# A third place for gathered features in the filtered-message stage of a graph network

### What does this kernel compute?

```python
filt = jax.nn.silu(rbf @ Wf1 + bf1) @ Wf2 + bf2      # made earlier in the kernel
msg = x[col] * filt
agg = jax.ops.segment_sum(msg, row, num_segments=x.shape[0])
```

### Which lines change?

The gathered features get a third place, in the region of x behind the third place of the records. All indices by step go from modulo two to modulo three, and the wait of a gather goes from the sum two steps back to the sum three steps back. To make room for the semaphore, the store of x's first rows counts on `w_more` instead of `x_out`.

```diff
         o_hg = o_pay + 2 * F_T * S_REC
-        hg = view(o_hg, LANES, 2 * F_T * D).rearrange("p (s j f) -> p s j f", s=2, j=F_T)
+        o_hg3 = o_x + 3 * PAIRS * LANES + F_T * S_REC
+        hg = [view(o_, LANES, F_T * D).rearrange("p (j f) -> p j f", j=F_T)
+              for o_ in (o_hg, o_hg + F_T * D, o_hg3)]
+        assert o_hg3 + F_T * D <= o_x + NT * D
...
-        feat_in = [sem(f"feat_in{n}") for n in range(2)]
+        feat_in = [sem(f"feat_in{n}") for n in range(3)]
...
-                sp.dma_start(by_node(t_x0)[a:b], xs0[a:b]).then_inc(s["x_out"], 16)
+                sp.dma_start(by_node(t_x0)[a:b], xs0[a:b]).then_inc(s["w_more"], 16)
...
-            sp.wait_ge(s["x_out"], 32)
+            sp.wait_ge(s["w_more"], 16 * len(W_MORE) + 32)
...
-                    if f >= 2 and j % TS_G == 0:
-                        pool.wait_ge(s["e_sum"], F_G * (f - 2) + j // TS_G + 1)
-                    G.indirect_dma_start(hg[:, f % 2, j, :], None, t_x1,
+                    if f >= 3 and j % TS_G == 0:
+                        pool.wait_ge(s["e_sum"], F_G * (f - 3) + j // TS_G + 1)
+                    G.indirect_dma_start(hg[f % 3][:, j, :], None, t_x1,
                                          bass.IndirectOffsetOnAxis(ap=pay_s[f % 3][:, j, S_IDX:S_IDX + 1].bitcast(I32),
-                                                                   axis=0)).then_inc(feat_in[f % 2], 16)
+                                                                   axis=0)).then_inc(feat_in[f % 3], 16)
...
-                        last = MM(sums_at(n), oh[:, f % 2, TS_G * g + j, :], hg[:, f % 2, TS_G * g + j, :],
+                        last = MM(sums_at(n), oh[:, f % 2, TS_G * g + j, :], hg[f % 3][:, TS_G * g + j, :],
                                   start=(j == 0), stop=(j == TS_G - 1))
...
-                    dve.wait_ge(feat_in[f % 2], 16 * F_T * (f // 2 + 1))
+                    dve.wait_ge(feat_in[f % 3], 16 * F_T * (f // 3 + 1))
                 cut = slice(TS_G * g, TS_G * (g + 1))
-                V.tensor_tensor(hg[:, f % 2, cut, :], hg[:, f % 2, cut, :], pay_s[f % 3][:, cut, 0:D], ALU.mult)\
+                V.tensor_tensor(hg[f % 3][:, cut, :], hg[f % 3][:, cut, :], pay_s[f % 3][:, cut, 0:D], ALU.mult)\
                     .then_inc(s["e_msg"], 1)
```

More of the change, by code:

```diff
@@ L518, in gnn_kernel @@
              gate_mm gate_act gate_blend gate_back gate_added
-             table_ready a_mm a_cp x_rest x_out""".split()}
+             table_ready a_mm a_cp x_rest""".split()}
         st_c = [sem(f"st_c{n}") for n in range(5)]
```

### Where does the old version spend its time?

One profiled execution on the slowest core, in us unless ns is written; L12 is line 12 of the kernel. 1 busy time (PEld: TensorE's weight loads), 2 busy tenths in 40 slices (PEclk: granted clock), 3 DMA queues, 4 the chain that ended last, 5 costly groups with the idle time before them and its releaser, 6 DMA issues.

```text
span 6041.9 us, 81888 instructions
## 1 busy us (share of the span) xinstructions
PE 4756.3 (79%) x22789; PEld 3281.7 (54%) x22789; DVE 4519.7 (75%) x5547; ACT 2124.0 (35%) x3776; POOL 2868.1 (47%) x3117
## 2 busy tenths in 40 slices
PE   5868999998999533678785787778789999956458
PEld 3437888887888533233334666666674555441213
DVE  8996776448999699899998999999863000269796
ACT  4654333344555143455542222222142000133233
POOL 2777777777777777880005777777600000000000
PEclk9859999999999755899997888888888999958777
DMA  8927964458999899774446777777722444047573
GB/s 224 248 40 206 286 207 138 138 190 294 308 310 310 284 330 326 220 250 129 130 131 222 232 232 234 234 234 236 202 53 73 151 155 143 0 124 230 172 230 119
DMA packets 701229, 1205.09 MB, mean 199 GB/s; under 512 B 269031, under 2 KB 487687, under 8 KB 686952
## 3 DMA queue, kind: packets, MB, share of 16 engines
q1 hardware_dynamic: 341054, 586.10, 33.1%
q0 software_dynamic: 134656, 328.87, 17.7%
q10 hardware_dynamic: 225194, 285.96, 14.1%
HBM read 712.47 MB, written 488.13 MB: 199 GB/s over the span
## 4 chain that ended last, share of the span: by engine, by line
PE 44%; DVE 31%; issue 11%; DMA 6%; POOL 5%; ACT 1%; SPq 1%; DVEq 0%; ACTq 0%; POOLq 0%
PE psall L1601 12%; PE psall L1634 10%; PE psall L1784 9%; DVE arena L2372 6%; DVE arena L2362 6%; DVE arena L2335 6%; POOL arena L1062 5%; DMA arena<-table_x,arena 4%; DVE arena L2594 3%; PE psall L1717 2%; PE psall L1590 1%; PE psall L1557 1%; DVE arena L2446 1%; DVE arena L2019 1%; PE psall L1748 1%
## 5 line engine op out<-in xcount | busy, mean ns | idle before, releaser
L1694 PE MATMUL psall<-arena 128*65 128x348 f32 (+5 forms) x2600 | 845.5, 473 | 249.3 <-DVE arena L2372 249.2
L1062 POOL DMA_INDIRECT arena<-table_x,arena x856 | 860.2, 1005 | 346.6 <-issue 264.6
L1027 POOL DMA_INDIRECT slots_by_block_pair<-arena x806 | 838.3, 1040 | 378.9 <-issue 218.5
L1049 POOL DMA_INDIRECT slots_by_src<-arena,pos_s x806 | 894.5, 1110 | 255.3 <-issue 233.0
L1601 PE MATMUL psall<-shared_w,arena 128*128 128x256 f32 x3264 | 755.8, 385 | 13.2 <-DVE arena L2265 13.2
L1227 ACT ACTIVATE arena<-psall 128x500 f32<-128x500 f32 (+3 forms) x668 | 306.1, 465 | 1264.9 <-PE psall L1729 946.2
L1694 PEld LDWEIGHTS psall<-arena 128*65 128x65 f32 (+1 forms) x2600 | 318.1, 130 | 775.7 <-issue 429.2
L1717 PE MATMUL psall<-arena 128*125 128x256 f32 x1712 | 535.2, 480 | 244.4 <-DVE arena L2427 244.2
L1601 PEld LDWEIGHTS psall<-shared_w,arena 128*128 128x128 f32 x3264 | 609.4, 192 | 89.5 <-DVE arena L2265 6.9
L1634 PE MATMUL psall<-arena 128*128 128x250 f32 x2880 | 625.7, 377 | 36.6 <-issue 17.4
L1634 PEld LDWEIGHTS psall<-arena 128*128 128x128 f32 x2880 | 541.9, 190 | 120.6 <-issue 54.3
(11 more groups left out here) (339 smaller groups left out, 7293.1 us busy)
## 6 DMA issues: line engine op xcount, KB each, us to landing
arena<-slots_by_src SPq DMA_DIRECT2D x107, 1040.0 KB
filters<-arena ACTq DMA_DIRECT2D x204, 520.0 KB
arena<-filters POOLq DMA_DIRECT2D x202, 520.0 KB, 5.9
slots_by_src<-shared_on SPq DMA_DIRECT2D x15, 4680.0 KB
weights_out<-arena ACTq DMA_DIRECT2D x125, 320.0 KB, 3.7
arena<-counts SPq DMA_DIRECT2D x50, 781.5 KB, 4.3
counts<-arena ACTq DMA_DIRECT2D x125, 312.5 KB
weights_in<-arena ACTq DMA_DIRECT2D x125, 312.5 KB
```

The costliest lines, as they stand in the source:

```text
L1027: G.indirect_dma_start(slots_c, bass.IndirectOffsetOnAxis(ap=pos_c[:, j, q:q + 1], axis=0), rec_c[:, c, :], None).then_inc(s["scattered_c" ...
L1049: G.indirect_dma_start(slots_s, bass.IndirectOffsetOnAxis(ap=pos_s[:, c:c + 1], axis=0), ring_s[:, g % SLOTS, c % TG, :], None).then_inc(r ...
L1062: G.indirect_dma_start(hg[:, f % 2, j, :], None, t_x1, bass.IndirectOffsetOnAxis(ap=pay_s[f % 3][:, j, S_IDX:S_IDX + 1].bitcast(I32), axis ...
L1694: last = MM(ps[use % 8][0:F + 1, 0:z - a], rows, g["e1"][:, q % g["RE"], a:z], start=(b == 0), stop=(b == NT - 1))
```

### How long did it take before?

| | |
|---|---|
| median of three runs | 6050.29 us (6040.68 to 6052.57) |
| profiled execution, its time | 6043.61 us |
| its span in the trace | 6041.9 us |
| busy: TensorE, VectorE, ScalarE, GpSimd | 79%, 75%, 35%, 47% |
| gathers (L1062) | 856, from 3211.0 to 4371.3 us |
| multiplication by the filter (L2427) | 428, from 3241.5 to 4388.3 us |
| DMA share from 3800 to 4000 us | 0.72, 234 GB/s |

### What was expected?

The prediction took the gather stage to be bound by GpSimd's issue of gathers. An earlier third group (3 us) and a late wait (2.4 us) give 5 us, 0.1% of the kernel: 6045 us, within 6030 to 6058 us.

### Did it help?

About level: a run takes 0.47% less time than it did.

| | median, us | lowest to highest, runs | ratio to before, 95% interval |
|---|---|---|---|
| before | 6054.6 | 6040.68 to 6057.75, 7 | |
| with the change | 6021.04 | 6012.1 to 6036.09, 7 | 0.9953 (0.9942 to 0.9964) |

The kernel is faster by 0.47%, 28 us at 6054.6 us (the two medians lie 33.6 us apart). The profiled execution took 6012.1 us with a span of 6010.4 us, 31.5 us less than that of before.

What follows compares the result with a forecast made beforehand.

Steps and rivals of the forecast that it cites:

- the stage is bound by the issue of the gathers: Gather stage, 3211.0 to 4371.3 us: GpSimd issuing 856 gathers sets the pace, not the room they land in.
- the pauses of about 4 us every 150 us: GpSimd's gaps in the gather stage: no releaser in the profile, and the change does not touch them.
- What the room is worth: Third place in the gather stage: at most 13.7 us of waits for TensorE's sum, of which 5 us forecast.
- an earlier start of the third step: Third group of eight gathers: starts when its records land near 3241 instead of at 3244.15, 3 us.
- a late wait for the sum: GpSimd's wait for TensorE's sum near the end of the gather stage: gives back at most 2.4 us.
- The way to a larger gain that was named: Gathers' mean over median hides 44 us; if half were waiting for a place, 6023 us; faster by over 0.2%: 0.16.
- The way to a slower kernel: Gathers running ahead lengthen landings by 0.15 us a group, 16 us over 107 groups, 6066 us; slower: 0.10.

### Why was the prediction wrong?

**The main cause.** The kernel became faster because the gathers of a step count on one of three semaphores instead of two, not because their rows have a third place. With two places and three semaphores the kernel took 6020.12 us, ratio 0.9945 (0.9931 to 0.9958); with three places and two semaphores 6047.52 us, ratio 0.9999 (0.9985 to 1.0013), both beside 6050.17 us for the kernel before; the change itself has 0.9953. With two semaphores, in the kernel before, GpSimd paused at every 112th gather, seven times, for 27.1 us in sum over the usual 0.30 us each. With three it never paused so.

**That the stage is bound by the issue of the gathers** held. What left GpSimd's 1160.3 us (34.8 us) left VectorE's waits for the rows (101.7 to 68.9 us, 32.8) and nearly all reached the end (the span fell by 31.5 us).

**The step that failed** is the one that said of the pauses of about 4 us every 150 us that they carry no releaser and that the change does not touch them. The trace did show them with the word "issue", but that means that the profile shows no releaser, not that there is none. They were waits for gathers in flight: in all 20 such pauses, in the kernel before, with one more gather ahead of the stage, and with three places on two semaphores, the gather started 1.80 us after the last count of the step before on its semaphore. With two places and three semaphores gather 113 starts 2.59 us before that count. The spacing of the pauses was a mark that was there to be read: 112 gathers exactly, whatever the time between. And the diff had three parts, of which the prediction costed the places and the gates and gave the third semaphore of the gathers no word.

**What the room is worth** was sized about right: 5 us were forecast, from an earlier start of the third step (3 us) and a late wait for the sum (2.4 us). The trace shows 4.0 and 2.4. Part of this is luck. That the records of the third step take about 10 us to land was read from 18 loads in 180.36 us, and that is the pace at which they are issued, each when its place comes free. In the kernel after, that load was issued at 3232.49 us and the gather that waited for it started at 3240.72, 8.2 us later. The wait of 1.37 us for the records of the fourth step, which took 1.1 us of the gain back, was not in the sum. With three semaphores and each gather waiting for the sum two steps back, the stage took 1136 us from first to last gather, with two places as with three; with the wait for the sum three steps back it was 1125.6. In whole kernels these 10 us are not to be told from zero: the ratio to the kernel before is 0.9956 with three places and the wait two steps back, 0.9945 with two places, and 0.9953 for the change, and their intervals overlap.

**The way to a larger gain that was named**, that the gathers longer than 0.953 us hide waits for a place (6023 us as the time), came near the measured time for a wrong reason: they kept their length, with 859.0 us of busy time after 860.2. **The way to a slower kernel**, longer landings as GpSimd runs ahead, did not show either; VectorE waited less.

**A first explanation fell too.** It was that the pausing gather waits for what a gather seven places on must wait for, TensorE's sum two steps back. With the third place and third semaphore but each gather waiting again for the sum two steps back there were no pauses and the kernel took 6018.46 us. With one more gather ahead of the stage one pause ended 0.17 us after TensorE had begun the sum that should have released it.

**What stays open** is why it comes once in 112 gathers, and why a third semaphore ends it. The Trainium skill, page "DMA: Bandwidth & Descriptors", section "SWDGE vs HWDGE vs iDMA", says that GpSimd appends the descriptors of its DMAs to rings in SBUF, from which the DMA engines drain them. A full turn of such a ring, at which GpSimd makes sure through the semaphores that earlier gathers are done, would fit the fixed count; no run here measured a ring. One more gather moved the pauses by a whole step of eight, back to the second gather of a step, and left six of seven, which a bare count of gathers does not explain. As to the semaphores, a wait that always goes to the step as many steps back as there are semaphores, less one, would fit what is measured: with two it is the step before, which is still landing; with three it is one that landed about 7 us earlier (an estimate from the 10 us of a step and the 2.6 us by which the step before lands too late). No run tested this. Four or more semaphores were not tried for the gathers.

### What carries over to other kernels?

Where GpSimd issues a long row of indirect DMAs, list its idle times by index and not only by sum: pauses at a fixed count of DMAs can be waits for landings, as they were here, even under the label "issue". Try one more completion semaphore in the rotation by itself, before spending memory on one more place; here it alone brought the 0.5% that the whole change did. When a diff changes places, gates and semaphores together, cost each, and undo each by itself.

### What did the runs show of the hardware that was not expected?

- GpSimd's pauses with indirect DMAs on two semaphores in turn: every 112 gathers of 128 rows of 1 KB, 3.2 to 6.5 us each over three kernels; on three semaphores none over 0.3 us to which the profile gives no releaser, in four kernels.
- In the four pauses of the kernel before in which VectorE waited too, the pause is 0.51 or 0.52 us longer than the time from the end of the last gather of the step before to VectorE's start (3.93 against 3.42, 4.64 against 4.12, 4.04 against 3.52, 5.02 against 4.50): a pause is about as long as the lag of landing.
- Over three kernels and 20 pauses, the pausing gather starts 1.80 us after the last count of the step before, to the hundredth.
- The first stage of the kernel has 806 scatters that count on one semaphore. There GpSimd pauses in both traces at every 113th, seven times, 2.98 to 9.39 us before the change. One of them, in the timeline of the kernel before:

```profile
459.53 0.97 POOL L1027 DMA_INDIRECT slots_by_block_pair<-arena  x1 [0.30 <-issue]
463.48 0.97 POOL L1027 DMA_INDIRECT slots_by_block_pair<-arena  x1 [2.98 <-issue]
464.75 0.98 POOL L1027 DMA_INDIRECT slots_by_block_pair<-arena  x1 [0.30 <-issue]
```

  In all seven of the kernel before the next scatter starts 1.83 us after the last count on their one semaphore. Whether more semaphores would end those was not tried, but the stage behind it has another 806 scatters, on four semaphores in turn and with 202 loads between them, and there GpSimd paused so once, for 2.6 us:

```profile
POOL slots_by_src L1049 <- issue: 233.0, 755, 2.6
```
- The Trainium skill, page "DMA: Bandwidth & Descriptors", section "Why a DMA increments its semaphore by 16 and not by 1", asks for one semaphore for each buffer in flight, for the sake of correct counts. Here the number of semaphores also had a price in time, 27.1 us of pauses with two, and the three that took them away are one more than the two places needed.
